# Node rows of a partition side by side, and edge features projected before they are summed

## The diff under test

Within a batch of 1,000 node rows, the rows of x are reordered on the host so that the ten rows of one partition lie side by side; the output is ordered back on the host. Loads and stores of node rows, x1 among them, then move ten rows of a partition as one run. Sources are renumbered on VectorE to the new order, and the renumbered edge list is written back and read by the window gathers. The statistics of the norm come back from memory straight into their place, without a transpose on TensorE. Edge features are handed over transposed, channels as rows. Their product with the weights comes first, a batch ahead, is copied by ScalarE, and is then summed over the edges by the membership matrix into the output bank. The bias of the node's own half is added to the rows of x1 on VectorE.

```diff
-            def nodes(k, j):
...
-                first = B * NODES * k + 2 * NODES * j
-                rows = x[first:first + 2 * NODES, :].rearrange("(t n) c -> n t c", n=NODES)
-                sp.dma_start(xn[:, k % 5, 2 * j:2 * j + 2, :], rows).then_inc(A.xn[k % 5], 16)
+            def nodes(k):
...
+                rows = x[GROUP * k:GROUP * (k + 1), :].rearrange("(p t) c -> p t c", t=B)
+                sp.dma_start(xn[:, k % 5, :, :], rows).then_inc(A.xn[k % 5], 16)
...
             def store(m):
                 sp.wait_ge(A.stat, STAT_STEPS * (m + 1))
-                rows = x1[2 * B * NODES * m:2 * B * NODES * (m + 1), :].rearrange("(t n) c -> n t c", n=NODES)
+                rows = x1[2 * GROUP * m:2 * GROUP * (m + 1), :].rearrange("(s p t) c -> p s (t c)", s=2, t=B)
                 slots = slice(2 * (m % 2), 2 * (m % 2) + 2)
-                sp.dma_start(rows, xo[:, slots, :, :].rearrange("n s t c -> n (s t) c")).then_inc(A.stored[m % 2], 16)
+                sp.dma_start(rows, xo[:, slots, :, :].rearrange("n s t c -> n s (t c)")).then_inc(A.stored[m % 2], 16)
...
-                    sp.dma_start(eaw[:, k % 4, t, 0:DE], ea[bass.ds(start, WIN), :]).then_inc(R.ea[k % 4], 16)
+                    sp.dma_start(eaT[0:DE, k % 3, t, :], ea[:, bass.ds(start, WIN)]).then_inc(R.ea[k % 3], 16)
...
+            def nodes1(k):
+                wait(sp, R.y, 3 * (k - 3))
+                rows = x1[GROUP * k:GROUP * (k + 1), :].rearrange("(p t) c -> p t c", t=B)
+                sp.dma_start(xn1[:, k % 4, :, :], rows).then_inc(R.xn[k % 4], 16)
 
             def store1(k):
                 sp.wait_ge(R.y, 3 * (k + 1))
-                rows = out[B * NODES * k:B * NODES * (k + 1), :].rearrange("(t n) c -> n t c", n=NODES)
+                rows = out[GROUP * k:GROUP * (k + 1), :].rearrange("(p t) c -> p t c", t=B)
                 sp.dma_start(rows, y1[:, k % 4, :, :]).then_inc(R.stored[k % 4], 16)
...
+            def renumber_sources():
+                dve.wait_ge(list_step, 3)
+                dve.tensor_copy(src_num, all_e[:, 0::2]).then_inc(renumber, 1)
...
+                dve.scalar_tensor_tensor(all_e[:, 0::2], src_part, float(B), src_tile, ALU.mult, ALU.add
+                                         ).then_inc(renumber, 1)
...
-            def features_out(k, i):
-                n = 2 * k + i
-                dve.wait_ge(R.ae, n + 1)
-                wait(dve, R.out, features_used(n - 4))
-                dve.tensor_copy(aeT[0:EW, n % 4, :, :],
-                                banks[2 + n % 2][0:EW, 0:5 * NODES].rearrange("c (t n) -> c t n", n=NODES)
-                                ).then_inc(R.ae_sb, 1)
+            def self_bias(k, i):
+                first, last = ((0, 8), (8, B))[i]
+                dve.wait_ge(R.relu, 2 * B * k + 2 * last)
+                dve.tensor_tensor(xn1[:, k % 4, first:last, 0:D], xn1[:, k % 4, first:last, 0:D],
+                                  selfb[:].unsqueeze(1).to_broadcast([NODES, last - first, D]), ALU.add
+                                  ).then_inc(R.xb, 1)
...
+            def features_out(k, g):
+                first, last = FOURS[g]
+                act.wait_ge(R.z, 3 * k + g + 1)
+                wait(act, R.out, 3 * (k - 1))
+                nc.scalar.copy(zsb[:, k % 2, first:last, :],
+                               banks[2 + (3 * k + g) % 2][:, 0:(last - first) * D].rearrange("e (t c) -> e t c", c=D)
+                               ).then_inc(R.z_sb, 1)
...
                 for t in range(B):
                     relu1(k, t)
+                    if t in (4, 6, 8) and real(k + 1):
+                        features_out(k + 1, (t - 4) // 2)
...
-            def features_sum(k, i):
...
-                for t in range(5 * i, 5 * i + 5):
-                    ins = nc.tensor.matmul(banks[2 + n % 2][0:EW, (t - 5 * i) * NODES:(t - 5 * i + 1) * NODES],
-                                           eaw[:, k % 4, t, :], member[:, (k + 2) % 3, t, :], start=True, stop=True)
-                ins.then_inc(R.ae, 1)
+            def features(k, g):
...
+                for t in range(first, last):
+                    ins = nc.tensor.matmul(banks[2 + n % 2][:, (t - first) * D:(t - first + 1) * D],
+                                           eaT[:, k % 3, t, :], weaug[0:EW, 0:D], start=True, stop=True)
+                ins.then_inc(R.z, 1)
...
-                    ins = nc.tensor.matmul(to, aeT[:, (2 * k + t // 5) % 4, t % 5, :], weaug[0:EW + 1, 0:D],
+                    ins = nc.tensor.matmul(to, member[:, (k + 2) % 3, t, :], zsb[:, k % 2, t, :],
                                            start=False, stop=True)
```

More of the change, by code:

```diff
@@ L22 @@
 BH = B * HEADS
+GROUP = B * NODES
+STAT_SPANS = ((0, 12), (12, 25), (25, 37), (37, BATCHES))
+HALF_UP = 12582912.0
 EPS = 1e-5
@@ L87, in build @@
     seg_rows = nc.dram_tensor("seg_rows", (TILES, SEG), F32, kind="Internal").ap()
+    edge_rows = nc.dram_tensor("edge_rows", (E, 2), I32, kind="Internal").ap()
     starts_dram = nc.dram_tensor("window_starts", (2 * TG, ROWS), I32, kind="Internal").ap()
@@ L109, in build @@
         kvb = sb("kvb", [128, 2 * D])
+        selfb = sb("selfb", [NODES, D])
         brow = sb("brow", [1, 6, D])
@@ L158, in build @@
         nwt = sb("nwt", [128, 2, 2 * B])
-        nstat = sb("nstat", [NODES, 2, TILES])
+        nstat = sb("nstat", [NODES, TILES, 2])
         pstat = sb("pstat", [ROWS, PB * B, 2])
@@ L207, in build @@
         long_count = sb("long_count", [1, 1], I32)
+        tile_row = sb("tile_row", [1, TILES], I32)
         next_long = sb("next_long", [1, TILES], I32)
@@ L217, in build @@
         fresh = mem_raw[0:ROWS, 2100:2100 + TG * (WIN + 1)].rearrange("r (g e) -> r g e", g=TG)
-        stat_t = prod_raw[0:ROWS, 0:TG * 2 * NODES].rearrange("r (g n s) -> r g n s", g=TG, s=2)
+        src_num = vw_raw[0:ROWS, 0:EROWS]
+        src_part = vw_raw[0:ROWS, EROWS:2 * EROWS]
+        src_tile = vw_raw[0:ROWS, 2 * EROWS:3 * EROWS]
+        src_group = hn_raw[0:ROWS, 0:EROWS]
         def xp(b):
@@ L293, in build @@
         stat_in = [sem(f"stat_in{g}") for g in range(TG)]
-        stat_turned = sem("stat_turned")
-        stat_ready = sem("stat_ready")
+        renumber = sem("renumber")
+        edges_out = sem("edges_out")
         ones_set = sem("ones_set")
@@ L349, in __init__ @@
                 self.xn = [s(f"nodes_loaded{n}") for n in range(4)]
-                self.ea = [s(f"edge_feat_loaded{n}") for n in range(4)]
+                self.ea = [s(f"edge_feat_loaded{n}") for n in range(3)]
                 self.member = s("member_built")
@@ L354, in __init__ @@
                 self.ha_sb = s("rows_copied")
-                self.ae = s("features_ready")
-                self.ae_sb = s("features_copied")
+                self.z = s("features_ready")
+                self.z_sb = s("features_copied")
+                self.xb = s("self_bias_added")
                 self.out = s("out_ready")
@@ L449, in stats_in, with edges_back @@
                 sp.wait_ge(stat_out[g], 16)
-                sp.wait_ge(idx_all, 3)
-                nodes = stat_rows[ROWS * NODES * g:ROWS * NODES * (g + 1), :]
-                sp.dma_start(stat_t[:, g, :, :], nodes.rearrange("(r n) s -> r n s", n=NODES)).then_inc(stat_in[g], 16)
+                first, last = STAT_SPANS[g]
+                with nc.allow_non_contiguous_dma(reason="80 bytes a run, once"):
+                    sp.dma_start(nstat[:, B * first:B * last, :].rearrange("p (b t) s -> p b (t s)", t=B),
+                                 stat_rows[GROUP * first:GROUP * last, :].rearrange("(b p t) s -> p b (t s)",
+                                                                                     p=NODES, t=B)
+                                 ).then_inc(stat_in[g], 16)
+            def edges_back():
+                sp.wait_ge(renumber, 10)
+                sp.dma_start(edge_rows.rearrange("(r c) two -> r (c two)", c=EROWS), all_e).then_inc(edges_out, 16)
             for b in range(2):
@@ L502, in _ @@
                 table_store(b)
+                if b == 4:
+                    edges_back()
                 if b == 10:
@@ L506, in _ @@
                     stats_out(b // 10 - 1)
-                if b == 21:
+                if b == 12:
                     stats_in(0)
@@ L510, in _ @@
                     stats_in(1)
-                if b == 31:
+                if b == 32:
                     stats_in(2)
@@ L557, in _ @@
             for k in range(4):
-                for j in range(5):
-                    nodes(k, j)
+                nodes(k)
             for k in range(2):
@@ L564, in _, with tile_rows @@
                     first_windows = window_registers(0)
[L565 to L572, removed]
+                if k >= 1 and real(k + 1):
+                    segments(k + 1)
+                if k >= 3 and k % 2 == 1:
+                    store((k - 3) // 2)
+                if real(k + 4):
+                    nodes(k + 4)
+            def tile_rows(table, tile):
```

(137 more changed lines are left out.)

57 lines of the change are left out of this document (10 added, 47 removed).

## The program it belongs to

```python
h = relu(layernorm(x))
q, k, v = h @ Wq + bq, h @ Wk + bk, h @ Wv + bv      # 4 heads of 32
alpha = softmax over the edges of a target of (q[dst] . k[src]) / sqrt(32)
x = x + segment_sum(v[src] * alpha, dst) + h @ Wskip + bskip

h = relu(layernorm(x))
h_self, hm = split(h @ W + b)                        # 128 -> 2 x 128
send = hm[src] + edge_attr_64 @ We + be              # 64 -> 128
send = send * max(degree[dst], 1)
x = x + h_self + segment_sum(send, dst)
```

## Baseline

| stretch of the span, us | TensorE busy | VectorE busy | ScalarE busy | GpSimd busy | DMA share |
|---|---|---|---|---|---|
| 90 to 480 (table, start of attention) | 304.18 | 300.17 | 241.84 | 93.64 | 0.70 |
| 480 to 1050 (attention) | 532.74 | 555.13 | 326.54 | 408.25 | 0.64 |
| 1050 to 1110 (seam) | 27.75 | 28.05 | 12.18 | 18.90 | 0.43 |
| 1110 to 1400 (messages) | 274.43 | 191.21 | 182.06 | 219.58 | 0.67 |

### Profiler output for the unedited kernel

How to read it: one execution, slowest core, us unless ns; L and a number is a source line. 1 busy time by engine, 2 the same in 40 slices (tenths; PEclk the granted TensorE clock), 3 DMA queues, 4 the chain that set the end, 5 groups by cost and what they waited for, 6 DMA issues and landing times. The chain is left out here.

```text
span 1737.1 us, 37007 instructions
## 1 busy us (share of the span) xinstructions
PE 1499.6 (86%) x12125; PEld 1383.0 (80%) x12126; DVE 1349.7 (78%) x3849; ACT 1008.3 (58%) x2472; POOL 982.9 (57%) x1020
## 2 busy tenths in 40 slices
PE   3776787758999999999999993799999999999996
PEld 2565666658888888888888883799999899999996
DVE  5878788729999999999999996466666666666664
ACT  3664667655565556555565550566666666666663
POOL 0110000047777777777777730777777777777773
PEclk9898999989999999999999996899999999999998
DMA  7776787664766767667676642666666666666662
GB/s 176 227 222 212 244 255 242 204 189 127 197 173 189 184 172 199 170 181 183 168 194 170 175 119 56 161 167 163 164 168 164 159 162 169 158 166 164 165 161 60
DMA packets 341528, 303.11 MB, mean 174 GB/s; under 512 B 102999, under 2 KB 306989, under 8 KB 336335
## 3 DMA queue, kind: packets, MB, share of 16 engines
q1 hardware_dynamic: 300439, 200.81, 42.2%
q0 software_dynamic: 40896, 99.90, 22.1%
HBM read 196.84 MB, written 103.72 MB: 173 GB/s over the span
## 5 line engine op out<-in xcount | busy, mean ns | idle before, releaser
L674 POOL DMA_INDIRECT sb_kv<-kv_rows,sb_src_all x500 | 497.0, 994 | 421.0 <-DMA kv_rows<-sb_kv 261.9
L701 POOL DMA_INDIRECT sb_kv<-x_rows,sb_src_all x500 | 473.8, 948 | 216.7 <-issue 145.1
L1450 ACT ACTIVATE sb_hn<-sb_xn 100x128 f32<-100x128 f32 x500 | 240.8, 482 | 263.8 <-DMA sb_kv<-x_rows,sb_src_all 156.8
L1163 DVE COPY sb_hT<-ps_b 128x400 f32<-128x400 f32 x250 | 143.0, 572 | 143.7 <-PE ps_b L1725 140.3
L1378 ACT ACTIVATE sb_hn<-sb_xn,sb_nstat 100x128 f32<-100x128 f32 x500 | 231.5, 495 | 14.6 <-DMA sb_xn<-in_x 14.6
L1453 ACT ACTIVATE sb_vw<-sb_kv 128x128 f32<-128x128 f32 x500 | 239.4, 479 | 0.0
L1525 PE MATMUL ps_b<-sb_w,sb_memberT 128*125 128x256 f32 x800 | 212.2, 408 | 10.7 <-DVE sb_kv L776 10.6
L1739 PE MATMUL ps_b<-sb_w,sb_hT 128*100 128x128 f32 x1000 | 196.5, 277 | 2.2
L1400 ACT COPY sb_memberT<-ps_b 100x512 f32<-100x512 f32 x150 | 75.8, 506 | 208.0 <-PE ps_b L1626 208.0
L1741 PE MATMUL ps_b<-sb_weaug,sb_memberT 66*100 66x128 f32 x1000 | 192.9, 274 | 0.0
L1740 PE MATMUL ps_b<-sb_w,sb_hT 128*100 128x128 f32 x1000 | 191.3, 273 | 0.0
(11 more groups left out here) (156 smaller groups left out, 3186.5 us busy)
## 6 DMA issues: line engine op xcount, KB each, us to landing
kv_rows<-sb_kv SPq DMA_DIRECT2D x40, 1120.0 KB
x_rows<-sb_xo SPq DMA_DIRECT2D x25, 1015.6 KB
sb_xn<-x_rows SPq DMA_DIRECT2D x250, 101.6 KB
sb_xn<-in_x SPq DMA_DIRECT2D x250, 100.0 KB
out_rows<-sb_xo SPq DMA_DIRECT2D x50, 500.0 KB
sb_kv<-in_edge_attr SPq DMA_DIRECT2D x500, 32.0 KB
sb_kv<-in_x SPq DMA_DIRECT2D x28, 560.0 KB
sb_kv<-kv_rows,sb_src_all POOLq DMA_INDIRECT x500
```

What stands on the lines that cost most here:

```text
L674: pool.indirect_dma_start(out=kvs[:, k % 4, t, :], out_offset=None, in_=kv_rows, in_offset=bass.IndirectOffsetOnAxis(ap=src_all[:, n:n + 1 ...
L701: pool.indirect_dma_start(out=xs1[:, k % 4, t, :], out_offset=None, in_=x1, in_offset=bass.IndirectOffsetOnAxis(ap=src_all[:, n:n + 1], ax ...
L1163: dve.tensor_copy(haT[:, n % 4, :, :, :], banks[n % 2][:, 0:4 * NODES].rearrange("c (t h n) -> c t h n", t=2, h=2)).then_inc(R.ha_sb, 1)
L1450: nc.scalar.activation(hn1[:, t, :], xn1[:, k % 4, t, 0:D], ACT.Relu, scale=xn1[:, k % 4, t, D:D + 1], bias=xn1[:, k % 4, t, D + 1:XW]).th ...
```

## On the chip

Change in run time: +3.0%.

The changed kernel takes 1793.62 us (median of 8 runs) beside 1740.64 us for the kernel before on the same chips: a ratio of 1.0302 (95% interval 1.0287 to 1.0317), 3% slower. Its profiled span is 1789.1 us.

The account below looks back on a forecast made before the run. GpSimd's gathers were taken to pace the message stage at 12.5 us a batch, unchanged. Seam gains of 5, 2 to 3 and perhaps 3 us, less about 4 for renumbering, summed to -7 us: 1732 us, range 1712 to 1747.

Parts of the forecast that it names:

- The change leaves the gathers alone.: Message stage: GpSimd's gathers, 1.25 us each and ten to a 12.5 us batch, set the pace and stay untouched.
- No change of pace, since TensorE's new batch of 11.9 us fits under 12.5.: Message stage: feature products add 0.5 us a batch to TensorE's 11.4 us, giving 11.9, still under the gathers' 12.5.
- The seams: Between stages and at the end: x1 store 5 us, output store 2 to 3, statistics perhaps 3, against about 4 lost.
- The last x1 store: Before the first message gather: 1 MB store, some 10 us, put at half in runs of 5.2 KB, gaining 5 us.
- The final output store: In the last 17 us of the kernel, where engines are almost idle: a gain of 2 to 3 us.
- 3 us were to be gained and 4 lost: Statistics skipping TensorE gain perhaps 3 us at attention's start; ten VectorE renumbering operations in the table stage cost about 4.
- The other side: Message stage: TensorE or ScalarE falls behind the gathers by 0.4 us a batch, 1752 us; chance of slower 0.21.

## Looking back

### Why the prediction was wrong

The forecast was 1732 us, slightly faster; the change made the kernel 3% slower, 1793.62 us beside 1740.64.

- **Main cause.** The bias of the node's own half used to ride in a TensorE product that ran anyway. The change makes it two VectorE additions over node rows in SBUF, 1.22 and 0.42 us a batch. The prediction did not price these additions at all. With them left out the kernel took 1763.4 us, 30 of the 53 us. They hurt in two ways. They stand ahead of the last four membership tiles, so TensorE waits about 1.06 us in each batch, and its batch is 13.48 us. And a gather issued during the large addition takes 1.9 us in place of 0.94, so that ten gathers take 13.45 us in place of 12.5.
- **"The change leaves the gathers alone."** That step failed. GpSimd's instructions were untouched, but not their length. The kernel before with nothing but one such addition, placed where it delays no matrix, took 1772.4 us, 33 us more, 26 of them behind the first message gather. With the matrix built earlier and the additions kept, the changed kernel took 1768.3 us, with gathers at 12.9 us a batch against 12.5.
- **"No change of pace, since TensorE's new batch of 11.9 us fits under 12.5."** TensorE's work was under-sized: undisturbed batches take 11.70 us before, where the prediction added up 11.4, and 12.36 us after. The change adds 0.66 us and not 0.5. That still fits under 12.5, and taking the 0.66 us away from the kernel with the earlier matrix moved it by under 3 us. What was wrong is to compare engines by their sums of work. TensorE was held by an order of work on VectorE: a copy, the addition, an output sum, two membership tiles, a copy, the addition, two membership tiles, and only then TensorE's next batch.
- **SyncE was not looked at.** The instruction that issues an edge-feature load takes SyncE a median of 0.333 us before and 0.476 us after, ten a batch. Reading the window starts into registers also takes longer, a median of 5.0 us a batch and not 3.5, but it does so too with the new row order alone, which lost 3 us. In the changed kernel SyncE still waited 28.9 us in 500, so its work is hidden behind the batch of 13.48 us; no run took the issues alone out of that kernel. It shows once the additions are gone: SyncE then waited 3.0 us in 500, and a batch took 12.8 us. With the additions left out and two issues a batch fewer, at the same bytes, the kernel took 1745.6 us. That is 6 us behind the kernel before, run beside it, where leaving out the additions alone had left 23.
- **Limits stand in parallel, so gains do not add.** With the additions kept, two issues fewer brought no clear gain (1768.3 and 1762.6 us, with intervals that overlap). With them left out, the same edit brought some 17 us.
- **The seams gave nothing.** The last x1 store was put at half its time in runs of 5.2 KB, a gain of 5 us that no run shows: it still moves 106 GB/s against 109, and the first message gather starts 1 us later. The final output store was to gain 2 to 3 us; from VectorE's last sum to the end it is 14.1 us after and 14.2 before. Ahead of attention 3 us were to be gained and 4 lost, and the first attention gather does start 1.3 us later, though the two were not measured apart. With the new row order and statistics kept and the edge features handled as before, the kernel took 1743.9 us beside 1740.9.
- **The other side was named, but too small and for another reason.** The prediction's worst case was TensorE or ScalarE behind the gathers by 0.4 us a batch, 1752 us. TensorE did fall behind, by 13.48 - 12.49 = 0.99 us, 50 us in fifty batches, but because it waited for VectorE, which the prediction did not name there.

About 6 us remain with both limits gone (1745.6 beside 1739.7). The layout's 3 us may be among them; they were not taken apart. Why issuing the load of 64 rows costs SyncE more than that of 128 was not tried either.

### What to carry to other kernels

Where gathers issued by GpSimd set the pace, price each new VectorE addition that reads both its inputs from SBUF as time on the gathers, and not as use of an idle engine. For every operation that a change adds, look for what stands behind it in the same in-order stream and who waits for that; the engine's busy share says nothing about it. When two or three engines run within 5% of each other, count the queue that issues the loads among them.

### What the runs showed of the hardware

An addition of 100 x 1024 floats with both inputs in SBUF took 1.22 us and held up a gather that GpSimd was issuing: 1.80, 1.90 and 2.15 us in place of 0.94, each ending 0.81 or 0.82 us after the addition. The gather of 2.15 us had begun 0.12 us before the addition and still waited for it. As the addition fixes the end, the loss depends on when the gather begins. From 1150 to 1650 us of the changed kernel 36 of 37 large additions meet a gather that begins 0.10 to 0.13 us after their start and takes 1.90 to 1.93 us. With the membership tiles built earlier 24 of 39 meet one of 1.06 to 1.90 us, and 15 lengthen none: there a gather had begun 0.02 to 0.13 us before the addition and kept its 0.94 or 0.95 us. Additions with one input in PSUM (0.69 us) and the membership tiles (0.56 us a pair) show no such mark: in the kernel before, which has both, none of 500 gathers took over 1.05 us.

The Trainium skill, "SBUF — State Buffer", section "Who interferes with whom", says that a VectorE instruction with two SBUF inputs contends with a GpSimd instruction that reads SBUF, since its second input comes through the read interface that both share. The trace agrees: gathers average 946 ns with the additions left out and 1040 ns in the changed kernel. That the shared interface is the reason is the page's account; no run here tests it against another.

In the timelines of the message stage a product's step on TensorE goes with the larger of its loaded and streamed columns: 0.172 us with 65 loaded and 100 streamed, 0.22 us with 128 in either place. So the feature product, with 128 columns loaded and 128 streamed, costs more than the feature sum it replaces, though it multiplies the same features. The transposes do not follow this: they load 128 columns and stream 100, and their step is 0.09 us.
